# A decoder layer on one core: two batches through the attention's entrance first, and the rest of it spread over the score steps

### What does this kernel compute?

```python
x = x + attn(layernorm(x))     # LN again with ln_g, ln_b; Q, K, V with biases; causal softmax; Wo, bo
x = x + einsum(quant_1x128(layernorm(x)), quant_128x128(ctx))      # per batch, (256 x 256)
xn = layernorm(x)
probs = softmax(xn @ router_w.T); rw, sel = top_k(probs, 8); rw /= rw.sum()
for e in range(32):
    acc += (silu(xn @ w_gate[e]) * (xn @ w_up[e])) @ w_down[e] * w_e
x = x + acc
```

### Which lines change?

The prologue now does the rows of batches 0 and 1, units 0 and 1 (Q and K of half 0, 8 heads) and their stacks. Units 2 to 7, all eight value tiles, the rows of batches 2 and 3 and the maxima and scales of the context go to steps 0 to 11. The order of units is changed: Q and K alternate. A unit's copy pf is dropped: ScalarE writes the rounded high part ph straight from PSUM, and VectorE makes the low part pl from PSUM and ph in one operation. From unit 2 on ScalarE copies all four stacks of a unit, which share two PSUM banks; for units 0 and 1 ScalarE and VectorE copy two each, as before. The loads of x come in another order, the context has a buffer of its own (it lay over the exponentials), and ScalarE's table of router weights is turned later.

```diff
@@ -53,10 +53,17 @@
 AV_LAG = 3
-UNITS = {4: (0, 1, 3, 1), 5: (2, 4, 5, 4), 6: (7, 8, 9, 7), 7: (11, 12, 13, 10)}
-PROJECT, STACK0, STACK1, VALUES = range(4)
+UNITS = {2: (0, 1, 1), 3: (1, 2, 3), 4: (4, 5, 6), 5: (6, 7, 8), 6: (8, 9, 9), 7: (10, 11, 11)}
+PROJECT, STACK0, STACK1 = range(3)
+VALUES_AT = (0, 1, 2, 3, 5, 7, 9, 11)
+LATE_ROWS = {1: 2, 2: 3}
+CTX_MAX = {0: 0, 1: 1, 2: 2, 3: 3}
+CTX_ACROSS = 4
+CTX_SCALE = 5
 CTX_T = 16
-BIAS_X = 4
+VALUE_PART = (0, 1, 2)
+VALUE_REST = (0, 1)
+BIAS_X = {1: (4, 5), 2: (6, 7)}
 AT = {"transpose": 2, "low": 3, "project": 4, "residual": 5, "LN2": 6, "scales": 7, "round": 9, "turn": 12,
...
     zf = sb("zf", [P, 2, KT, S], F32)
-    pf = sb("pf", [P, 2, HALF], F32)
     ph = sb("ph", [P, 2, HALF], F32R)
     pl = sb("pl", [P, 2, HALF], F32R)
-    wraw = sb("wraw", [P, 4, KT, D], F32)
-
-    wstage = sb("wstage", [P, 2, 3, 768], F32, over=address["pf"])
+    cw = sb("cw", [P, 2 * NB, D], F32)
...
@@ -361,19 +370,21 @@
         def project_bank(u):
-            return u % 2 if u < 4 else 2 + u % 2 if u < 7 else M0
+            return 2 + u % 2
         def stack_bank(u, lp):
-            return 2 + lp if u < 4 else 4 + lp % 2 if u < 7 else M0 + lp % 2
-
-        def stack_evac(eng, u, which_eng, part=None):
-
-
-            half, which, mt = u // 4, u % 4 // 2, u % 2
+            return (0, 1, 4, 5)[lp] if u < 2 else 4 + lp % 2
+
+        def stacked_by_act(u, lp):
+
+            return 2 * u + lp // 2 + 1 if u < 2 else 4 * (u - 1) + lp + 1
+
+        def stack_evac(eng, u, which_eng, lps):
+
+
+            half, which, mt = u // 4, u % 2, u % 4 // 2
             dst = kst if which else qst
-            for lp in range(which_eng, 4, 2):
...
+            def load_weight(i, w):
+                sp.dma_start(wraw[:, i], w.rearrange("(t p) n -> p t n", p=P)).then_inc(d_w[i], 16)
+
             load_rows(0)
-            for i, w in enumerate((Wq, Wk)):
-                sp.dma_start(wraw[:, i], w.rearrange("(t p) n -> p t n", p=P)).then_inc(d_w[i], 16)
-            for b in range(1, NB):
-                load_rows(b)
-            for i, w in ((2, Wv), (3, Wo)):
-                sp.dma_start(wraw[:, i], w.rearrange("(t p) n -> p t n", p=P)).then_inc(d_w[i], 16)
+            load_rows(1)
+            load_weight(0, Wq)
+            load_weight(1, Wk)
+            load_rows(2)
+            load_rows(3)
+            load_weight(2, Wv)
+            load_weight(3, Wo)
+            sp.wait_ge(g["wqk"], 2)
             sp.dma_start(cw[:, :, :], ctx_2048.rearrange("e (a p) k -> p (e a) k", p=P)).then_inc(d_ctx, 16)
             for b in range(NB):
@@ -568,6 +584,7 @@
                 if b == 0:
                     sp.wait_ge(g["wlo"], 2)
                     sp.wait_ge(g["rp"], 32)
+                    sp.wait_ge(g["csb"], NB)
                     for par_g in range(2):
                         load_group(sp, par_g, par_g)
...
+            rsqrt(pool, 0, 2)
             pool.wait_ge(g["yzero"], 3)
             for i in (2, 3):
                 pool.wait_ge(g["whi"], i + 1)
                 pool.tensor_tensor(wl[:, i], wraw[:, i], wh[:, i].bitcast(F32), ALU.subtract).then_inc(g["wlo"], 1)
-
+            pool.wait_ge(d_bias, 32)
             for t in range(4):
-                for i in range(2):
-                    value_rest(pool, t, i)
+                add_output_bias(pool, t)
+            rsqrt(pool, 0, 3)
+
             for step in range(STEPS):
-                for i in range(2):
-                    u = unit_of(step - i, VALUES)
-                    if u is not None:
-                        value_rest(pool, u, i)
-                if step < NB:
-                    pool.wait_ge(g["csc"], 1)
-                    c4 = cw[:, 2 * step:2 * step + 2, :].rearrange("p a (k c) -> p (a k) c", c=P)
-                    pool.tensor_tensor(c4, c4, wam[:, 4, 4 * step:4 * step + 4].unsqueeze(2).to_broadcast([P, 4, P]),
+                if step in LATE_ROWS:
+                    rows_lo(LATE_ROWS[step])
+                for i in (1, 0):
+                    t = values_of(step - VALUE_REST[i])
+                    if t is not None:
+                        value_rest(pool, t, i)
+                e = step - CTX_SCALE - 1
+                if 0 <= e < NB:
+                    if e == 0:
+                        pool.wait_ge(g["csc"], 1)
+                    c4 = cw[:, 2 * e:2 * e + 2, :].rearrange("p a (k c) -> p (a k) c", c=P)
+                    pool.tensor_tensor(c4, c4, wam[:, 4, 4 * e:4 * e + 4].unsqueeze(2).to_broadcast([P, 4, P]),
                                        ALU.mult).then_inc(g["cs1"], 1)
-                e = step - 2
+                e = step - CTX_SCALE - 3
                 if 0 <= e < NB:
                     pool.wait_ge(g["cs3"], e + 1)
                     e2 = slice(2 * e, 2 * e + 2)
                     pool.tensor_tensor(cw[:, e2, :], cw[:, e2, :], cm[:, e2, :], ALU.add).then_inc(g["cs4"], 1)
-                e = step - NB - 2
+                e = step - CTX_SCALE - 4
                 if 0 <= e < NB:
                     pool.wait_ge(g["cs4"], e + 1)
                     e2 = slice(2 * e, 2 * e + 2)
                     pool.tensor_tensor(cq[:, e2, :], cw[:, e2, :], cm[:, e2, :], ALU.subtract).then_inc(g["csb"], 1)
-                if BIAS_X <= step < BIAS_X + NT:
-                    if step == BIAS_X:
-                        pool.wait_ge(d_bias, 32)
-                        pool.wait_ge(ln_zn[0], NT)
-                    add_output_bias(pool, step - BIAS_X)
...
@@ -699,32 +721,24 @@
             for dst, v in ((bvb, bv), (bob, bo)):
                 act.dma_start(dst[:, :], v.rearrange("(a n) -> a n", a=1).partition_broadcast(P)).then_inc(d_bias, 16)
             act.dma_start(rw_sb[:, :], router_w).then_inc(d_rw, 16)
-            for i in range(4):
+            def weight_hi(i):
+
                 act.wait_ge(d_w[i], 16)
                 act.activation(wh[:, i], wraw[:, i], ACT.Copy).then_inc(g["whi"], 1)
-            act.wait_ge(g["rtp"], 1)
-            act.activation(par[:, :], ps[:, M1, KT * NE:KT * NE + 8], ACT.Copy).then_inc(g["rwt"], 1)
-            act.activation(rwt[:, :, :], ps[:, M1, 0:KT * NE].rearrange("p (k e) -> p k e", k=KT), ACT.Copy
-                           ).then_inc(g["rwt"], 1)
-            for b in range(NB):
+
+            def rows_hi(b):
+
                 act.wait_ge(g["zff"], 2 * b + 2)
                 act.activation(zth[:, :, bs(b)], zf[:, b % 2], ACT.Copy).then_inc(g["zh"], 1)
-            act.wait_ge(g["rwt"], 1)
+
             def projected(u):
-                which, mt = u % 4 // 2, u % 2
+                which, mt = u % 2, u % 4 // 2
                 act.wait_ge(g["pj"], u + 1)
                 if u >= 2:
-                    act.wait_ge(g["pll"], u - 1)
-                act.activation(pf[:, u % 2], ps[:, project_bank(u), :], ACT.Identity,
-                               bias=par[:, 4 + 2 * which + mt:5 + 2 * which + mt]).then_inc(g["pff"], 1)
-
-            def stacked(u):
-
-                for i in range(3):
-                    value_part(act, u, i)
-                    if i < 2:
-                        stack_evac(act, u, 0, i)
+                    act.wait_ge(g["rp"], 4 * (u - 1))
+                act.activation(ph[:, u % 2], ps[:, project_bank(u), :], ACT.Identity,
+                               bias=par[:, 4 + 2 * which + mt:5 + 2 * which + mt]).then_inc(g["phh"], 1)
...
@@ -732,23 +746,23 @@
                 act.activation(wT_sb[:, h * HALF:(h + 1) * HALF], ps[0:NE, M1, :], ACT.Copy
                                ).then_inc(g["wte"], 1)
-            for u in range(4):
+            weight_hi(0)
+            weight_hi(1)
+            act.wait_ge(g["rtp"], 1)
+            act.activation(par[:, :], ps[:, M1, 0:8], ACT.Copy).then_inc(g["rwt"], 1)
+            act.wait_ge(g["rwt"], 1)
+            rows_hi(0)
+            rows_hi(1)
+            weight_hi(2)
+            weight_hi(3)
+            for u in range(2):
                 projected(u)
-                if u >= 1:
...
@@ -756,10 +770,21 @@
                         act.wait_ge(d_max[b - 1], 64)
                     act.activation(mneg[:, 0, :], ps[0:NH, M1, 0:S], ACT.Copy, scale=-1.0
                                    ).then_inc(g["mng"], 1)
+                u = unit_of(step, PROJECT)
+                if u is not None:
+                    projected(u)
+                for i in range(2):
+                    u = unit_of(step, STACK0 + i)
+                    if u is not None:
+                        stack_evac(act, u, 0, (2 * i, 2 * i + 1))
+                if step in LATE_ROWS:
+                    rows_hi(LATE_ROWS[step])
+                for i in (2, 1, 0):
+                    t = values_of(step - VALUE_PART[i])
+                    if t is not None:
+                        value_part(act, t, i)
                 m = step - LAG
                 if 0 <= m < NB * NPAIR:
-                    if m == 0:
-                        act.wait_ge(g["csb"], NB)
```

(252 more changed lines are left out.)

63 lines of the change are left out of this document (12 added, 51 removed).

### What did one profiled run look like?

One profiled execution on the slowest core, in us unless ns is written; L12 is line 12 of the kernel. 1 busy time (PEld: TensorE's weight loads), 2 busy tenths in 40 slices (PEclk: granted clock), 3 DMA queues, 4 the chain that ended last, 5 costly groups with the idle time before them and its releaser, 6 DMA issues.

```text
span 406.6 us, 5800 instructions
## 1 busy us (share of the span) xinstructions
PE 338.4 (83%) x2037; PEld 265.0 (65%) x2037; DVE 234.2 (58%) x458; ACT 204.4 (50%) x328; POOL 282.3 (69%) x225
## 2 busy tenths in 40 slices
PE   0369658799988847467799898998999999999995
PEld 0247446456665635455588677886888888888883
DVE  4786687766577576655555474544543544444433
ACT  2226422389876978521665444735454454445331
POOL 3363276968878979493488786749896877986830
PEclk9999998999996969559699999999999999999999
DMA  7400000026000000000852674364664665466101
GB/s 230 155 1 0 2 0 1 6 65 172 2 6 2 6 0 2 0 2 22 235 168 67 174 195 133 95 162 115 191 172 130 177 193 166 122 164 202 61 0 52
DMA packets 53053, 37.05 MB, mean 91 GB/s; under 512 B 36025, under 2 KB 46689, under 8 KB 53025
## 3 DMA queue, kind: packets, MB, share of 16 engines
q1 hardware_dynamic: 52528, 35.93, 31.8%
q10 hardware_dynamic: 496, 0.76, 0.6%
HBM read 35.36 MB, written 1.18 MB: 90 GB/s over the span
## 4 chain that ended last, share of the span: by engine, by line
PE 65%; DVE 13%; ACT 8%; POOL 6%; issue 3%; DMA 2%; SPq 1%; POOLq 0%; DVEq 0%; ACTq 0%
PE ps L444 50%; POOL ptl L656 2%; PE ps L938 2%; DMA wraw<-in_L_attn_Wo 2%; PE ps L886 2%; ACT pt L766 2%; DVE pl L1200 2%; PE ps L942 2%; PE ps L1100 2%; DVE hl L543 2%; PE ps L959 2%; DVE mx L1331 2%; PE ps L887 2%; PE ps L962 1%; DVE stats L1133 1%
## 5 line engine op out<-in xcount | busy, mean ns | idle before, releaser
L343 POOL TENSOR_TENSOR gl<-wstage,gh 128x768 fp32r<-128x768 f32 x48 | 88.7, 1851 | 20.5 <-ACT gh L428 20.5
L356 POOL TENSOR_TENSOR tg<-sg,wb 128x512 f32<-128x512 f32 x48 | 70.1, 1461 | 26.9 <-ACT sg L414 25.1
L543 DVE TENSOR_TENSOR hl<-hf,hh 128x512 fp32r<-128x512 f32 x48 | 53.3, 1111 | 42.4 <-ACT hh L418 42.4
L444 PE MATMUL ps<-zth,gh 128*128 128x512 f32 x192 | 77.1, 402 | 0.7 <-ACT sg L414 0.7
L444 PE MATMUL ps<-ztl,gh 128*128 128x512 f32 x192 | 75.9, 395 | 0.0
L444 PE MATMUL ps<-zth,gl 128*128 128x512 f32 x192 | 75.9, 395 | 0.0
L539 DVE TENSOR_TENSOR hf<-ps,tg 128x512 f32<-128x512 f32 x48 | 33.1, 691 | 56.9 <-POOL tg L356 56.8
L418 ACT ACTIVATE hh<-hf 128x512 fp32r<-128x512 f32 x48 | 30.2, 630 | 70.3 <-DVE hf L539 70.3
L656 POOL TENSOR_TENSOR ptl<-pt,pth 128x768 f16<-128x768 f32 x32 | 52.8, 1653 | 11.1 <-ACT pth L772 10.8
L428 ACT ACTIVATE gh<-wstage 128x768 fp32r<-128x768 f32 x48 | 39.9, 839 | 21.3 <-PE ps L444 11.8
L444 PEld LDWEIGHTS ps<-zth,gh 128*128 128x128 f32 x192 | 37.0, 193 | 8.9 <-ACT sg L414 1.1
(11 more groups left out here) (154 smaller groups left out, 636.3 us busy)
## 6 DMA issues: line engine op xcount, KB each, us to landing
wstage<-in_L_ffn_w_gate SPq DMA_DIRECT2D x32, 192.0 KB, 3.8
wstage<-in_L_ffn_w_up SPq DMA_DIRECT2D x32, 192.0 KB, 4.3
wstage<-in_L_ffn_w_down SPq DMA_DIRECT2D x16, 384.0 KB, 5.0
wb<-routing_t SPq DMA_DIRECT2D x32, 192.0 KB, 3.0
wb<-routing_t SPq DMA_DIRECT2D x32, 128.0 KB, 2.9
wb<-routing_t SPq DMA_DIRECT2D x32, 64.0 KB, 2.7
xs<-in_x SPq DMA_DIRECT2D x4, 256.0 KB, 7.8
cw<-in_ctx SPq DMA_DIRECT2D x1, 1024.0 KB, 9.9
```

The lines of the kernel that those rows point to most:

```text
L343: pool.tensor_tensor(gl[:, r % 2, part], wstage[:, r % 2, part], gh[:, r % 2, part].bitcast(F32), ALU.subtract).then_inc(g["glo"], 1)
L356: pool.tensor_tensor(tg[:, q % 2], sg[:, q % 2], wb[:, r % 2, c], ALU.mult).then_inc(g["tmul"], 1)
L444: mm = pe.matmul(dst, a, b, start=first and k == 0 and j == 0, stop=last and k == n - 1 and j == 2, skip_group_check=True)
L543: dve.tensor_tensor(hl[:, q % 3], hf[:, q % 2], hh[:, q % 3].bitcast(F32), ALU.subtract).then_inc(g["hlo"], 1)
```

### How long did it take before?

| | |
|---|---|
| median of three runs | 409.87 us (408.71 to 411.47) |
| the profiled execution's own time | 408.42 us |
| span of that execution's trace | 406.6 us |
| TensorE matmul busy | 338.4 us (83%) |
| VectorE busy | 234.2 us (58%) |
| ScalarE busy | 204.4 us (50%) |
| GpSimd busy | 282.3 us (69%) |
| mean granted TensorE clock | 0.944 of full speed |

### Faster or slower?

New time over old: 0.9701, so faster.

| | before | after |
|---|---|---|
| median on the same chip | 410.67 us (408.71 to 411.73) | 398.26 us (397.4 to 398.82) |
| ratio, 95% interval | | 0.9701 (0.9657 to 0.9746) |
| profiled execution: own time, span | 408.42, 406.6 us | 398.41, 396.6 us |
| VectorE, ScalarE, GpSimd busy | 234.2, 204.4, 282.3 us | 219.5, 209.9, 280.5 us |

A forecast was written before the change was run, and what follows sets the result against it. Until step 11 no engine was taken as full, the chain of waits hopping between TensorE, ScalarE and VectorE. Step 0 20 us earlier, less 8 us in steps 0 to 11, gains 12 to 13: 409.9 becomes about 397 us, range 389.5 to 405.

The forecast's parts named there:

- Prologue: Start to step 0: first projection about 9 us earlier, then about 11 us saved; step 0 near 26 us, 20 earlier.
- A lead at one step reaches the end: From step 11 to the end: the list of steps is the same, so a gain at step 11 should carry through.
- What step 11 gains should reach the end: Step 11 to the end: same list of steps, so the 12 to 13 us gained should remain at the end.
- Steps 0 to 11 grow by 8 us: Steps 0 to 11: with the added units, value tiles, rows and context maxima, 39.3 us becomes 47 us, 8 longer.
- ScalarE's copies and the two stack banks: Steps 0 to 11: ScalarE's work fits, but two banks for the stacks pace TensorE at the copies.
- some 32 us for this stretch: ScalarE in steps 0 to 11: 24 stack copies 16.3 us, 24 value parts 10.2 us, plus projections and rows.
- the total of 397 us: Whole kernel: 409.9 us becomes about 397, range 389.5 to 405; chance 0.82 of faster by over 1%.

### Why was the prediction right, and where its steps were not?

**The main cause of the outcome.** The score steps start 19.7 us earlier, because the prologue makes two units for two batches in place of four units for four batches, four value tiles and the context's scales, and because the work moved into the steps costs less there than it did ahead of them: steps 0 to 11 take up 10.8 us more of TensorE's busy time (34.69 us for 23.88) and grow by 6.4 us. Steps 11 to 16 pay back another 2.5 us; 10.0 us are left at the end in the traces, 12.4 us by the medians. With two of the units put back ahead of step 0 that step came 7.8 us later and the kernel took 405.45 us.

In these runs the move paid only where ScalarE also copied all the stacks in the steps. Four kernels show it, all with the low parts taken from PSUM: with all work in its old place and the copies shared between ScalarE and VectorE 404.63 us; in its old place with ScalarE copying all stacks of units 4 to 7, 404.75 us; with the work moved and every second stack of units 2 to 7 copied by VectorE, 405.15 us; and with both, the changed kernel, 398.26 us, against about 410 us before. The move without the low parts from PSUM was not run.

**Prologue: right.** The prediction had the first projection 9 us earlier, about 11 us from there to step 0, and step 0 near 26 us. It came 7.9 us earlier, 9.9 us lay between, and the scores of step 0 began at 25.36 us. Of the 7.9 us 3.2 are not a matter of batches but of ScalarE's order: with the layer norm's scales copied after all four weights, as before, the first projection began at 18.68 in place of 15.51 us, and the kernel took 402.06 us. Of the 19.7 us at step 0, 7.8 are the two units by the run that put them back, 3.5 this order, and 2.1 the low parts from PSUM by the run that had them alone; if these add, some 6 us are left (an estimate from these numbers) for the value tiles, the context's scales, the other two batches and the new order of the loads, which no run put back.

**A lead at one step reaches the end: right for a plain delay.** With the scales copied after all four weights step 0 came 3.46 us later and the span was 3.5 us longer, with 3.4 to 3.6 us in between at every step looked at. In this kernel the steps neither absorbed nor amplified that delay of the start.

**"What step 11 gains should reach the end": a term was missing.** The lead of 13.3 us at step 11 was 10.8 us at step 16. GpSimd had been given the context's rounding up to the very step at which the exponentials' low parts begin; it took up the first at 73.09 us though its input was there at 71.0, and ScalarE then stood for 2.51 us. With the eight adds taken off GpSimd these five steps took 12.49 us in place of 15.42. That shows the backlog as the holder, though not its wait alone: behind the wait TensorE's granted clock was 0.50 from 74.9 to 81.6 us, and with the adds moved it averaged 0.99 over the five steps. It was no gain in all, since VectorE, which got the adds, was 3.7 us slower in steps 7 to 11, and the kernel took 400.13 us.

**Steps 0 to 11 grow by 8 us: nearly right, for a wrong reason.** By the maxima they grew by 6.4 us, from 33.5 to 39.9 (the 39.3 us that the prediction had for them before began at the first scores and ended at the second transposed scores, one step late). But the prediction named ScalarE's copies and the two stack banks as the pace. In steps 0 to 11 of the changed kernel TensorE's stack products (L904) waited 1.1 us in all for those copies (waited for: us in total, times, longest):

```profile
PE ps L954 <- ACT kst L395: 1.6, 1, 1.6
PE ps L904 <- DVE pl L1204: 1.1, 2, 0.6
PE ps L904 <- ACT qst L397: 0.7, 2, 0.4
...
PE ps L904 <- ACT kst L395: 0.4, 1, 0.4
```

And when VectorE took half of these copies, each bank had a reader of its own, and steps 0 to 11 got 4.8 us longer, not shorter; some 3.0 us of that came at full clock, the rest in stretches that held a lower clock (0.57 for some 3 us, twice). What stands in its place: TensorE is busy 34.7 of the 39.9 us, and of the chain of waits through them about 20 us lie on TensorE, 9 on GpSimd and 5 on VectorE, so TensorE's own work, and not the copies, is the largest part of it. VectorE's list has no room left beside it: the next scores wait for its maxima, and every copy or rounding put ahead of them delayed them, with the stacks as with the context's adds. The prediction also put ScalarE at some 32 us for this stretch; it was busy 24.9, as two of the 24 copies and four of the 24 value parts fell behind step 11, and half of the copies are Q's, at 0.594 and not 0.678 us.

The Trainium skill, TensorEngine Tiling (Array Packing), section PSUM Bottleneck, advises to use both ScalarE and VectorE for copies out of PSUM, for a TensorE that tiling has made faster than these copies; here the measurement goes the other way, 405.15 us shared against 398.26 with ScalarE alone, and decides. That VectorE's queue is strictly first in, first out is told by the Trainium skill, PSUM — Partial Sum Buffer, section Engine vs sequencer instructions; the trace with the shared copies agrees, with the maxima at 61.77 us right behind a copy and a rounding.

**The cheaper split: not in the sum.** The prediction gave it no term. By itself, all work in its old place, it took the kernel to 404.63 us, about 5 us. VectorE's copy of the high part (0.44 to 1.12 us each) goes, and its low part from PSUM takes 0.75 us, where it took 0.97 us on the average before.

So that the total of 397 us came so near 398.26 is in part luck. In the traces the lead at the end is 10.0 us, where the prediction had 12 to 13: it counted the steps too dear by about 2 us, missed the 2.5 us of steps 11 to 16 and the last 0.9 us, and had no term for the cheaper split, which lies inside the gains measured. The medians differ by 12.4 us because the profiled execution before was 2.3 us under its median (408.42 against 410.67). How the gain divides between parts can't be said as a sum, since they lean on each other, as the four times above show. Left open is how much of the 7.2 us that two units ahead of step 0 cost (405.45 us) is their work and how much the lower clock that followed, 0.77 and 0.72 of full speed from 40 to 60 us.

### What carries over to other kernels?

When engines walk one list of steps, look for the engine whose result opens the next step, here VectorE with its maxima, and put nothing ahead of that result that another engine can take: the copies of 0.7 us were better all on ScalarE, which was busy 24.9 of the 39.9 us. A long prologue can be spread over the steps, but check what is still queued on each engine at the step where its heavy work begins. A delay at the start was worth its full length at the end here, so it pays to look for a small copy that is queued behind a late DMA.

### What did the runs show of the hardware?

The matmuls ahead of step 0 ran at half rate at first, after TensorE had stood idle for 5.71 us. In TensorE's timeline of the changed kernel the 512-column matmuls start 0.43 us apart at 19 us (1.2 GHz) and 0.23 us apart at 20.5 us (2.4 GHz), while the granted clock in the windows view reads 1.00 throughout; there the pitch, not that column, tells the level.

```profile
19.09 0.63 PE L455 MATMUL ps<-zth,wl 128*128 128x512 f32 x1
19.52 0.63 PE L455 MATMUL ps<-zth,wh 128*128 128x512 f32 x1
...
20.56 0.39 PE L904 MATMUL ps<-ph,R 128*128 128x512 f32 x1
20.79 0.39 PE L905 MATMUL ps<-pl,R 128*128 128x512 f32 x1
```

So the two projections took 5.21 us, where one alone took 1.40 us later on, at 2.4 GHz: bringing work forward did not bring it forward at full rate. The Trainium skill, TensorE: Matmul & The Clock Gate, section What's actually happening, has the throttled level as the default that activity releases; the two pitches agree.

The granted clock fell behind waits. In the changed kernel TensorE waited 0.95 us and then had 0.50 from 74.9 to 81.6 us; with two units put back ahead of step 0 it waited 1.07 and 1.45 us between 43 and 46.4 us, and the mean clock was 0.77 and 0.72 in the two stretches from 40 to 60 us; with every second stack copied by VectorE it waited 1.78 and 1.64 us ahead of two stretches at 0.57. So part of what a wait of TensorE cost in these runs came after the wait; that every wait brings such a fall is not shown.

VectorE can be slower beside GpSimd: the four instructions that build the selectors took 1.67 us together in the kernel before, with GpSimd idle, and 3.16 us in the changed one, beside GpSimd's low parts. There the two that began while GpSimd worked took 0.93 and 1.52 us, and the two behind its last low part 0.87 us together. The Trainium skill, Perfetto Trace Analysis, section Optimizing Scalar/DVE Operations, says that the two share a read port of SBUF; these numbers agree with that, but no run here isolates the port.
